# GpSimd takes over every second even conversion of the adjacency

## Chip, cores and metric

One Trainium2 chip, one of its cores. The metric is the device time of one execution in microseconds; the kernel is run several times and the median is given.

## What is computed

Two stages of graph attention over N = 4096 nodes with 64 channels, with a dense 0/1 adjacency of 4096 x 4096 int32 (64 MiB), which has few ones. Each stage: layer norm and relu, then attention; the second stage is two such layers with elu and a mixing of 0.2 of the input, followed by a product with `mlp_w`. So three attention layers in all read the same adjacency.

```python
e = leaky_relu(u[:, None] + v[None, :] + c, alpha)     # alpha 0.01, then 0.2 and 0.2
scores = jnp.where(adj > 0, e, NEG_INF)
out = softmax(scores, axis=1) @ Wh
```

## The kernel before, in words

The exponential of a leaky relu is one of two products, exp(u)exp(v) or exp(alpha u)exp(alpha v), by the sign of u + v + c. So the kernel makes only two bit masks for each pair of nodes (edge and sign positive, edge and sign negative), takes them as fp8 weights of TensorE, and multiplies them with prepared rows `Y` of exp(v)·Wh in three bf16 parts.

The rows are worked in NB = 8 blocks of 512 rows; a block goes over the 4096 columns in NG = 8 groups of 512. One block and one group are a **unit**. In every unit:

- ScalarE writes the signs of 4 column tiles, four 128x512 activations (L663), in layers 1 and 2 three of them, with the fourth on VectorE (L993);
- VectorE makes the negative mask (L1160, "mask, signs") and the positive one (L1138, "mask, room"), both 128x512 words of four packed bytes;
- TensorE does 32 matmuls (L494).

Layer 0 also brings the adjacency in. Its 64 pieces (1 MiB each, 128x2048 int32) come over the SP queue (L389) into four stages in `room`, in order, each when the piece four before it has been converted (`wait_converted`). A conversion turns a piece into bytes with one bit: piece i has pair i // 16, block parity u = i % 2 and group i % 16 // 2. Even pieces go straight to `mask` (bit 0x20), odd ones to `oddbits` (bit 0x10), and `join` ors the odd ones into the mask (L841, L844). Pieces 0 to 8 are converted in the start-up. After that piece i is converted in the unit i - AHEAD (AHEAD = 9): by ScalarE, two units later in its own order, when i % 4 = 1 (L692), else by VectorE (L832), in unit b*NG + g between the two mask operations. The join of a pair of pieces follows two units after the odd one.

Between the mask operations VectorE also does the row work of the block before, from g=1 to g=5: sums out of PSUM (L1048), scaling, the division, the residual, statistics (L1083) and then `next_h` (L1096), which waits for the reciprocal root. This root is GpSimd's (`rstd`, L557 and L559), at FACTOR_AT = 5 in its order. From block 3 on, the rows `Y` of the next layer are prepared on the side: `product` on GpSimd (L583, PRODUCT_AT = 1), `high` on ScalarE (L678), `rest` on VectorE (L926, g=4), `mid` on ScalarE (L683), `low` on GpSimd (L571, LOW_AT = 7).

GpSimd's order in a block of layer 0 is thus: product at g=1, root at g=5, low at g=7; it waits for semaphores only and has no lockstep with VectorE. In block 0 its first work is `low` of groups 5 to 7.

Of the kernel before, what the change touches and what calls it, by code (L numbers as in the profile page):

```python
# [27 lines left out]
U8 = mybir.dt.uint8  # L28
# [3 lines left out]
ALU = mybir.AluOpType  # L32
# [12 lines left out]
NB = T // BT  # L45
GT = 4
NG = T // GT
# [42 lines left out]
def build(nc, x, adj, bias0, mlp_b, w, wT, a0, lT, attn, lin_b, mlp_w, u_rows, out):  # L90
# [3 lines left out]
    with ExitStack() as ctx:  # L94
# [3 lines left out]
        def sem(name):  # L98
            return ctx.enter_context(nc.semaphore(name))
# [71 lines left out]
        shift_ready = sem("shift_ready")  # L171
        stage_read = sem("stage_read")
        stage_read_act = sem("stage_read_act")
        edges_ready = sem("edges_ready")
        act_signs = sem("act_signs")
        dve_signs = sem("dve_signs")
# [60 lines left out]
        def edges(pair, g):  # L237
            return mask[:, bass.ds(pair, 1), g * GW:(g + 1) * GW].rearrange("p o w -> p (o w)")
# [67 lines left out]
        def group_of(i):  # L306

            return i // 16, i % 2, i % 16 // 2

        def by_act(i):  # L310
            return i >= AHEAD and i % 4 == 1

        def acts_up_to(i):
            return sum(by_act(k) for k in range(i + 1))

        def wait_converted(eng, i):

            acts = acts_up_to(i)
            if by_act(i):
                eng.wait_ge(stage_read_act, acts)  # L320
            else:
                eng.wait_ge(stage_read, i + 1 - acts)

        def wait_all_converted(eng):

            wait_converted(eng, NB * NG - 1)
            eng.wait_ge(stage_read_act, acts_up_to(NB * NG - 1))

        def u_batch(layer, n):

# [44 lines left out]
        @block.sync  # L375
        def _(sp):
            for n in range(QUARTERS):
                sp.dma_start(X[:, quarter(n), :], x_v[:, quarter(n), :]).then_inc(x_in[n], 16)
            sp.dma_start(rhs[0:C, :, 0:C], w).then_inc(params_in, 16)
            sp.dma_start(rhs[C:P, :, 0:C], w).then_inc(params_in, 16)  # L380
            sp.dma_start(attn_sb[:, :], attn).then_inc(params_in, 16)
            sp.dma_start(avu[:, 0, :], a0).then_inc(params_in, 16)
            sp.dma_start(bias_sb[:, :], bias0).then_inc(params_in, 16)

            for i in range(NB * NG):
                pair, u, g = group_of(i)
                if i >= STAGES:
                    wait_converted(sp, i - STAGES)
                sp.dma_start(stage(i % STAGES), adj[(2 * pair + u) * NG + g]).then_inc(adj_in[i % STAGES], 16)  # L389

            def store(pair, u):
                for half in (0, 1) if is_last(pair, u) else (None,):
                    sp.wait_ge(x_added, shares(2, pair, u, half))
                    sp.dma_start(tiles(out_v, pair, u)[:, tt(half), :], tiles(X, pair, u)[:, tt(half), :]).then_inc(stored, 16)

            blocks(store)
            sp.wait_ge(stored, 16 * (NB + 1))
# [145 lines left out]

        @block.gpsimd
        def _(pool):
            pool.memset(ident[:, :], 0.0).then_inc(cleared, 1)
            pool.memset(ones[:, :], 1.0).then_inc(cleared, 1)
            pool.memset(minus_half[:, :], -0.5).then_inc(cleared, 1)
            pool.memset(half_one[:, :], 0.5).then_inc(cleared, 1)
            pool.wait_ge(cleared, 4)  # L550
            pool.affine_select(out=ident[:, :], in_=ident[:, :], compare_op=ALU.not_equal, fill=1.0,
                               base=0, pattern=[[-1, P]], channel_multiplier=1).then_inc(const_ready, 1)

            def rstd(n, to, var):
                pool.wait_ge(var_ready, n + 1)
                pool.sem_inc(pool_passed, 1)
                pool.tensor_scalar(to, var, EPS, None, ALU.add).then_inc(var_raised, 1)  # L557
                pool.wait_ge(var_raised, n + 1)
                pool.tensor_tensor(to, to, minus_half[:, 0:to.shape[1]], ALU.pow).then_inc(rstd_ready, 1)  # L559

            def all_tiles(t):
                return t[:, :].rearrange("p (o c) -> p o c", o=1).broadcast_to([P, T, C])

            for n in range(QUARTERS):
                t = quarter(n)
                rstd(n, small[:, 2, t], first_mv[:, t, 1])

            def low(layer, m):

                pool.wait_ge(y_mid, layer * NG + m + 1)  # L570
                pool.tensor_tensor(parts(layer, m, 2), yf[:, m % 2, :, :, :], parts(layer, m, 1), ALU.subtract).then_inc(y_built, 1)  # L571

            for m in range(EARLY):
                low(0, m)
            for layer in range(LAYERS):
                def product(m, layer=layer):

                    n = (layer + 1) * NG + m
                    pool.wait_ge(y_built, n - 1)
                    pool.wait_ge(bd_ready, (layer + 1) * QC + m + 1)  # L580
                    t = slice(m * GT, (m + 1) * GT)
                    for k in range(2):
                        last = pool.tensor_tensor(yf[:, m % 2, :, k, :], Wh[:, t, :], wide(bd[:, k, t], E1), ALU.mult)  # L583
                    last.then_inc(y_product, 1)

                for g in range(NG):
                    if EARLY <= g + 3 < NG:
                        low(layer, g + 3)
                def add(pair, u, layer=layer):
                    first = isinstance(pair, int) and pair == 0  # L590
                    for g in range(NG):
                        m = 2 * pair + u - 3
                        if layer < 2 and m >= 0 and g == PRODUCT_AT:
                            product(m)
                        if layer < 2 and m >= 0 and g == LOW_AT:
                            low(layer + 1, m)
                        if layer == 0 and g == FACTOR_AT and not (first and not u):
                            row_rstd(*before(pair, u))

                def row_rstd(pair, u, half=None):  # L600

                    rstd(QUARTERS + nth(pair, u, half), small[:, 2, tt(half)], mv[:, tt(half), 1])

                if layer == 1:
                    pool.wait_ge(x_added, shares(0, *LAST, 1))
                    pool.tensor_tensor(X[:, :, :], X[:, :, :], all_tiles(mlpb_sb), ALU.add).then_inc(x_biased, 1)
                blocks(add)
                for half in range(2):
                    if layer == 0:
                        row_rstd(*LAST, half)  # L610
# [201 lines left out]
        def _(dve):  # L812
# [161 lines left out]
            for layer in range(LAYERS):  # L974
# [135 lines left out]
                def bits(pair, u, layer=layer, rows=rows, next_h=next_h, own_signs=own_signs,  # L1110
# [30 lines left out]
                    for g in range(NG):  # L1141
# [26 lines left out]
                        i = b * NG + g + AHEAD  # L1168
                        if layer == 0 and i - JOIN_LATE < NB * NG and (i - JOIN_LATE) % 2:
                            join((i - JOIN_LATE) // 2)  # L1170
                        if layer == 0 and i < NB * NG and not by_act(i):
                            convert(i)
                        between(g, 1)
                        if not start:
# [76 lines left out]
```

## Time and profile before

| | |
|---|---|
| median of 3 runs | 724.24 us (723.97 to 724.36) |
| profiled execution | 723.46 us, span 721.4 us |
| mean granted clock of TensorE | 0.965 |
| busy in the span: TensorE, VectorE, ScalarE, GpSimd | 83%, 85%, 68%, 13% |
| chain of work that ended last | TensorE 51%, VectorE 27%, ScalarE 8%, GpSimd 4% |

Times in the profile count from the start of the span. Layer 0's units run from about 50 us to the end of its last block near 297 us; layers 1 and 2 take about 210 us each. A busy share is an average over the whole span, and the layers have different limits, so each stretch is to be read on its own. A row with a number of instructions (x4) gives the time of all together. In a timeline, the text in brackets is the idle time of the engine ahead of the row and what ended it.

### The profile page before, as it was taken

Reading aid. Unit: us, or ns where it says so; the run is one execution under the profiler, and the core shown is the slowest. Engines: PE = TensorE matmul, PEld = TensorE weight load, DVE = VectorE, ACT = ScalarE, POOL = GpSimd, SP = SyncE. Lnnn points to the kernel's source line nnn. Section 1 sums busy time; section 2 is a strip of 40 time slices with the busy share of each in tenths; the row PEclk is TensorE's granted clock in tenths of the full one; section 3 lists DMA queues with packets and bytes.
Section 4 is the critical chain, followed back from the end, with each engine's and each line's share of the span. In section 5 each row is a group of like instructions: output and inputs, shape, how many; then the busy total and the mean of one; then the engine's idle time right before and its main releaser. Section 6 shows DMA issues by size and latency. Waiting matters only on the chain.

```text
span 721.4 us, 16459 instructions
## 1 busy us (share of the span) xinstructions
PE 597.3 (83%) x6509; PEld 568.0 (79%) x6509; DVE 612.3 (85%) x1429; ACT 490.5 (68%) x875; POOL 91.0 (13%) x80
## 2 busy tenths in 40 slices
PE   3527889978878869378999999979489999999975
PEld 2326778868778758368999999968379999999965
DVE  6998999999999993798798999994699778877783
ACT  4568969979889882565667796762566676677740
POOL 5112110221321310040000111100030000000000
PEclk9999999999999999698999999999699999999999
DMA  8875798969678200000000000000000000000000
GB/s 309 297 257 235 259 344 318 323 233 373 268 292 320 105 1 17 0 16 16 16 2 16 17 16 16 2 1 17 1 16 17 24 23 16 10 23 25 9 1 15
DMA packets 16198, 76.94 MB, mean 107 GB/s; under 512 B 3002, under 2 KB 4346, under 8 KB 7930
## 3 DMA queue, kind: packets, MB, share of 16 engines
q1 hardware_dynamic: 11776, 69.34, 25.7%
q10 hardware_dynamic: 4346, 6.56, 3.2%
q8 instruction: 51, 0.84, 0.5%
q14 instruction: 25, 0.20, 0.1%
HBM read 74.79 MB, written 1.10 MB: 105 GB/s over the span
## 4 chain that ended last, share of the span: by engine, by line
PE 51%; DVE 27%; ACT 8%; issue 8%; POOL 4%; DMA 1%; SPq 1%; DVEq 0%; ACTq 0%; POOLq 0%
PE ps L494 48%; ACT signs L663 6%; DVE room L1160 3%; DVE room L1138 3%; POOL small L559 2%; DVE S L1048 2%; DVE oddbits L832 2%; PE ps L444 2%; DVE mask L832 1%; DVE yf L926 1%; DVE hn L1096 1%; DVE yf L920 1%; DVE num L1062 1%; DVE mask L844 1%; DVE S L1053 1%
## 5 line engine op out<-in xcount | busy, mean ns | idle before, releaser
L663 ACT ACTIVATE signs<-U,vc 128x512 int8<-128x512 f32 x640 | 402.3, 711 | 20.1 <-PE ps L444 7.1
L494 PE MATMUL ps<-Y,room 128*128 128x195 bf16 x4096 | 369.7, 250 | 47.9 <-DVE room L1138 42.4
L494 PEld LDWEIGHTS ps<-Y,room 128*128 128x128 fp8e4 x4096 | 353.8, 98 | 60.0 <-issue 43.4
L1160 DVE SCALAR_TENSOR_TENSOR room<-mask,signs 128x512 uint32<-128x512 uint32 x192 | 133.5, 696 | 26.1 <-issue 21.7
L1138 DVE SCALAR_TENSOR_TENSOR room<-mask,room 128x512 uint32<-128x512 uint32 x192 | 138.7, 722 | 0.8
L494 PE MATMUL ps<-room 128*128 128x195 bf16 x1024 | 97.6, 256 | 9.1 <-DVE room L1138 5.6
L494 PEld LDWEIGHTS ps<-room 128*128 128x128 fp8e4 x1024 | 91.9, 101 | 12.1 <-issue 6.4
L494 PE MATMUL ps<-Yodd,room 128*128 128x195 bf16 x1024 | 91.4, 249 | 7.0 <-DVE room L1138 6.0
L494 PEld LDWEIGHTS ps<-Yodd,room 128*128 128x128 fp8e4 x1024 | 88.6, 98 | 8.3 <-issue 4.7
L1048 DVE TENSOR_REDUCE S<-ps 128x260 f32<-128x780 f32 (+1 forms) x54 | 44.9, 874 | 35.0 <-PE ps L494 35.0
L993 DVE TENSOR_SCALAR signs<-U,nvc 128x512 uint8<-128x512 f32 x128 | 64.9, 507 | 0.0
L797 ACT ACTIVATE S<-S 128x256 f32<-128x256 f32 (+1 forms) x18 | 7.1, 395 | 61.5 <-DVE S L1069 61.5
L571 POOL TENSOR_TENSOR Y<-yf,Y 128x520 bf16<-128x520 f32 x16 | 26.4, 1648 | 173.8 <-ACT Y L683 173.8
L624 ACT ACTIVATE hT<-ps 128x256 f32<-128x256 f32 (+1 forms) x27 | 9.5, 352 | 57.0 <-PE ps L430 57.0
L832 DVE TENSOR_SCALAR mask<-room 128x2048 uint8<-128x2048 int32 x32 | 40.2, 1257 | 0.0
L683 ACT CAST Y<-yf 128x520 bf16<-128x520 f32 x16 | 10.1, 633 | 32.4 <-DVE yf L926 32.4
L583 POOL TENSOR_TENSOR yf<-Wh,bd 128x260 f32<-128x260 f32 x20 | 21.2, 1078 | 84.3 <-ACT bd L671 84.3
L692 ACT ACTIVATE oddbits<-room,half_one 128x2048 int8<-128x2048 int32 x14 | 27.9, 1994 | 0.2 <-DMA room<-adj_dram 0.2
L430 PE MATMUL ps<-ident,hn 128*128 128x128 f32 x48 | 10.2, 283 | 20.4 <-DVE hn L1096 11.2
L557 POOL TENSOR_SCALAR small<-mv 128x4 f32<-128x4 f32 (+1 forms) x9 | 3.7, 415 | 158.6 <-DVE mv L1083 158.6
L946 DVE TENSOR_TENSOR X<-X,ps 128x256 f32<-128x256 f32 (+1 forms) x27 | 10.4, 384 | 15.1 <-ACT Wh L637 8.5
L430 PEld LDWEIGHTS ps<-ident,hn 128*128 128x128 f32 x48 | 5.5, 142 | 22.2 <-issue 22.2
(115 smaller groups left out, 422.6 us busy)
## 6 DMA issues: line engine op xcount, KB each, us to landing
room<-adj_dram SPq DMA_DIRECT2D x64, 1024.0 KB, 7.2
U<-u_rows_dram ACTq DMA_DIRECT2D x24, 256.0 KB, 3.3
X<-x_dram SPq DMA_DIRECT2D x4, 256.0 KB, 4.4
out_dram<-X SPq DMA_DIRECT2D x7, 128.0 KB, 3.0
out_dram<-X SPq DMA_DIRECT2D x2, 64.0 KB, 1.6
rhs<-mlp_w_dram ACTq DMA_DIRECT2D x2, 48.0 KB, 4.8
rhs<-w_dram SPq DMA_DIRECT2D x2, 48.0 KB, 4.9
signs<-wT_dram ACTq DMA_DIRECT2D x1, 48.0 KB, 3.7
```

Source lines behind the costliest of these rows:

```text
L430: last = pe.transpose(bank(k, 0)[:, i * P:(i + 1) * P], h, ident[:, :])
L444: last = pe.matmul(bank(k, 1 + i % 2)[:, at + cols.start:at + cols.stop], turned_h(layer, pair, u)[c, i // 2 * P:(i // 2 + 1) * P], rhs[c, ...
L494: last = pe.matmul(bank(u, i)[:, k * PARTS * E1:(k + 1) * PARTS * E1], weights(s, which, jj, i), yhat(layer, j, k), start=(j == 0 and k == ...
L571: pool.tensor_tensor(parts(layer, m, 2), yf[:, m % 2, :, :, :], parts(layer, m, 1), ALU.subtract).then_inc(y_built, 1)
L583: last = pool.tensor_tensor(yf[:, m % 2, :, k, :], Wh[:, t, :], wide(bd[:, k, t], E1), ALU.mult)
L663: last = act.activation(s8[:, jj * BW:(jj + 1) * BW], urow(layer, pair, u), ACT.Sign, bias=vc[:, j:j + 1])
L692: act.activation(to.bitcast(I8), stage(i % STAGES), ACT.Sign, bias=half_one[:, :], scale=-1.0).then_inc(stage_read_act, 1)
L832: dve.tensor_scalar(to.bitcast(U8), stage(i % STAGES), 0.0, float(BIT[u]), ALU.is_gt, ALU.mult).then_inc(stage_read, 1)
L993: last = dve.tensor_scalar(s8[:, jj * BW:(jj + 1) * BW], urow(layer, pair, u), nvc[:, j:j + 1], float(BIT[0] | BIT[1]), ALU.is_lt, ALU.mult)
L1048: last = dve.tensor_reduce(S[:, t, k, :], ps[:, u, t, k * PARTS * E1:(k + 1) * PARTS * E1].rearrange("p t (q c) -> p t c q", q=PARTS), AX. ...
L1138: dve.scalar_tensor_tensor(out=slot(s, 1), in0=edges(pair, g), scalar=bit, in1=slot(s, 0), op0=ALU.bitwise_and, op1=ALU.bitwise_xor).then_ ...
L1160: dve.scalar_tensor_tensor(out=slot(s, 0), in0=edges(pair, g), scalar=bit, in1=signs[:, g % TSLOTS, :], op0=ALU.bitwise_and, op1=ALU.bitwi ...
```

## The change

GpSimd converts the pieces with i % 4 = 2 from piece 10 on (10, 14, ..., 62): 14 pieces, all even, which go to `mask`. VectorE no longer converts them. That leaves VectorE four conversions of the eight of a block, and ScalarE and GpSimd two each. GpSimd does them at g=1 and g=5 of blocks 0 to 6, ahead of what else it has in that unit: ahead of `product` at g=1 and of the root at g=5. Its waits: the piece's transfer. Whoever waits for a piece now waits for the semaphore of its converter. In block 0, and in the first block of the other layers, the three `low` of groups 5 to 7 move into the loop, to g=2 to 4, and so in layer 0 behind GpSimd's conversion of piece 10.

```diff
+        def by_pool(i):
+            return i >= AHEAD and i % 4 == 2
+
+        def by_dve(i):
+            return not by_act(i) and not by_pool(i)

         def wait_converted(eng, i):
-            acts = acts_up_to(i)
-            if by_act(i):
-                eng.wait_ge(stage_read_act, acts)
-            else:
-                eng.wait_ge(stage_read, i + 1 - acts)
+            done, by = (stage_read_act, by_act) if by_act(i) else (stage_read_pool, by_pool) if by_pool(i) else (stage_read, by_dve)
+            eng.wait_ge(done, sum(by(k) for k in range(i + 1)))
...
         @block.gpsimd
         def _(pool):
+            def convert(i):
+
+                pair, u, g = group_of(i)
+                pool.wait_ge(adj_in[i % STAGES], 16 * (i // STAGES + 1))
+                pool.tensor_scalar(edges(pair, g).bitcast(U8), stage(i % STAGES), 0.0, float(BIT[u]), ALU.is_gt, ALU.mult
+                                   ).then_inc(stage_read_pool, 1)
...
-                for g in range(NG):
-                    if EARLY <= g + 3 < NG:
-                        low(layer, g + 3)
                 def add(pair, u, layer=layer):
                     first = isinstance(pair, int) and pair == 0
                     for g in range(NG):
                         m = 2 * pair + u - 3
+                        i = (2 * pair + u) * NG + g + AHEAD
+                        if layer == 0 and i < NB * NG and by_pool(i):
+                            convert(i)
+                        if first and not u and EARLY <= g + 3 < NG:
+                            low(layer, g + 3)
                         if layer < 2 and m >= 0 and g == PRODUCT_AT:
                             product(m)
...
-                        if layer == 0 and i < NB * NG and not by_act(i):
+                        if layer == 0 and i < NB * NG and by_dve(i):
                             convert(i)
```

## Rows read from the trace of the kernel before

**Rows 1.** The page, busy time, share and instructions of each engine:

```profile
PE 597.3 (83%) x6509; PEld 568.0 (79%) x6509; DVE 612.3 (85%) x1429; ACT 490.5 (68%) x875; POOL 91.0 (13%) x80
```

**Rows 2.** Stretches: length, busy time (instructions), clock, DMA share; a block of layers 0, 1:

```profile
199.19:228.13 28.94, 23.89 (x270) 22.51 (x268) 28.26 (x61) 25.73 (x44) 6.16 (x5) 1.00 0.80 309
...
351.00:374.00 23.00, 23.00 (x271) 22.70 (x269) 18.49 (x43) 16.41 (x31) 0.61 (x1) 1.00 0.04 13
```

**Rows 3.** Timeline, VectorE, units g=0 and g=1: start, duration, operation, idle time before:

```profile
225.78 0.69 DVE L1160 SCALAR_TENSOR_TENSOR room<-mask,signs 128x512 uint32<-128x512 uint32 x1 [0.43 <-ACT signs L663]
226.39 1.22 DVE L832 TENSOR_SCALAR mask<-room 128x2048 uint8<-128x2048 int32 x1
227.53 0.68 DVE L1138 SCALAR_TENSOR_TENSOR room<-mask,room 128x512 uint32<-128x512 uint32 x1
```

**Rows 4.** Timeline, several engines, units g=4 and g=5; last row VectorE in block 1:

```profile
210.00 0.67 DVE L844 TENSOR_TENSOR mask<-mask,oddbits 128x512 uint32<-128x512 uint32 x1
210.59 0.38 DVE L1083 BATCH_NORM_AGGREGATE mv<-stats 128x2 f32<-128x6 f32 x4
...
211.46 0.69 DVE L926 TENSOR_TENSOR yf<-yf,Yodd 128x520 f32<-128x520 f32 x1
...
211.71 2.22 POOL L559 TENSOR_TENSOR small<-small,minus_half 128x4 f32<-128x4 f32 x1
...
212.19 0.64 ACT L683 CAST Yodd<-yf 128x520 bf16<-128x520 f32 x1 [3.21 <-DVE yf L926]
212.68 1.22 DVE L832 TENSOR_SCALAR mask<-room 128x2048 uint8<-128x2048 int32 x1
...
214.04 1.57 DVE L1096 TENSOR_SCALAR hn<-X,mv,small 128x64 f32<-128x64 f32 x4
...
102.63 0.98 DVE L1096 TENSOR_SCALAR hn<-X,mv,small 128x64 f32<-128x64 f32 x4 [0.50 <-POOL small L559]
```

**Rows 5.** Timeline, VectorE, block 0:

```profile
60.08 0.69 DVE L841 SCALAR_TENSOR_TENSOR mask<-oddbits,mask 128x512 uint32<-128x512 uint32 x1 [1.85 <-ACT oddbits L692]
```

**Rows 6.** Timeline, VectorE and GpSimd, where the bias is added in layer 1:

```profile
321.65 4.99 DVE L1138 SCALAR_TENSOR_TENSOR room<-mask,room 128x512 uint32<-128x512 uint32 x1
...
321.40 4.69 POOL L606 TENSOR_TENSOR X<-X,mlpb_sb 128x2048 f32<-128x2048 f32 x1
```

**Rows 7.** Timeline, GpSimd's product and VectorE beside it:

```profile
220.14 2.52 POOL L583 TENSOR_TENSOR yf<-Wh,bd 128x260 f32<-128x260 f32 x2 [5.26 <-ACT bd L671]
220.55 1.65 DVE L832 TENSOR_SCALAR mask<-room 128x2048 uint8<-128x2048 int32 x1
...
222.11 1.10 DVE L1138 SCALAR_TENSOR_TENSOR room<-mask,room 128x512 uint32<-128x512 uint32 x1
```

**Rows 8.** Transfers of the adjacency in two stretches: issues with their starts, time to landing:

```profile
L389 SPq DMA_DIRECT2D room<-adj_dram x2: 328/890/1451, 201.1 to 201.5; - x2
DMA to landing us min/median/max: 6.6/7.7/8.7
...
L389 SPq DMA_DIRECT2D room<-adj_dram x2: 328/380/432, 217.2 to 217.6; - x2
DMA to landing us min/median/max: 5.3/6.4/7.4
```

**Rows 9.** Timeline, GpSimd, `low` in block 0:

```profile
70.03 3.33 POOL L571 TENSOR_TENSOR Y<-yf,Y 128x520 bf16<-128x520 f32 x1 [2.23 <-ACT Y L683]
73.54 1.13 POOL L571 TENSOR_TENSOR Y<-yf,Y 128x520 bf16<-128x520 f32 x1 [0.17 <-ACT Y L683]
```

**Rows 10.** Timeline of TensorE, and stretches of it with the granted clock:

```profile
62.62 7.26 PE L494 MATMUL ps<-Y,room 128*128 128x195 bf16 x64 [3.57 <-issue]
...
71.86 2.90 PE L494 MATMUL ps<-Y,room 128*128 128x195 bf16 x32 [1.79 <-DVE room L1138]
...
62.00:64.00 2.00, 1.39 (x10) 0.68 1.00 418
64.00:66.00 2.00, 2.00 (x15) 0.50 0.99 418
```

More of the change, by code:

```diff
@@ L173, in build @@
         stage_read_act = sem("stage_read_act")
+        stage_read_pool = sem("stage_read_pool")
         edges_ready = sem("edges_ready")
@@ L311, in by_act @@
             return i >= AHEAD and i % 4 == 1
-        def acts_up_to(i):
-            return sum(by_act(k) for k in range(i + 1))
+        def by_pool(i):
+            return i >= AHEAD and i % 4 == 2
+        def by_dve(i):
+            return not by_act(i) and not by_pool(i)
         def wait_converted(eng, i):
-            acts = acts_up_to(i)
-            if by_act(i):
-                eng.wait_ge(stage_read_act, acts)
-            else:
-                eng.wait_ge(stage_read, i + 1 - acts)
+            done, by = (stage_read_act, by_act) if by_act(i) else (stage_read_pool, by_pool) if by_pool(i) else (stage_read, by_dve)
+            eng.wait_ge(done, sum(by(k) for k in range(i + 1)))
         def wait_all_converted(eng):
-            wait_converted(eng, NB * NG - 1)
-            eng.wait_ge(stage_read_act, acts_up_to(NB * NG - 1))
+            for done, by in ((stage_read, by_dve), (stage_read_act, by_act), (stage_read_pool, by_pool)):
+                eng.wait_ge(done, sum(by(k) for k in range(NB * NG)))
         def u_batch(layer, n):
```

## The prediction

> **What bounds the kernel now.** I read the page's totals first: DVE (VectorE) is the busiest engine, GpSimd (POOL) works 13% of the span [rows 1]. That speaks for handing work over, but a share is a mean, and the moved converts run only in layer 0. So next I cut layer 0 into its blocks by the stretches view. From 199.19 to 228.13 us a block of eight units takes 28.9 us; in it DVE works 28.3 us, ScalarE (ACT) 25.7, the TensorE (PE) 23.9, DMA 80% and POOL 6.2. A block of layer 1 takes 23 us with PE full [rows 2]. So in layer 0 DVE sets the pace, PE could take back 5 us a block and ACT about 3.
>
> Then the timeline, around the two converts that move. Write b for the block and g for its unit; convert i runs in unit i-9, so the moved ones (i = 10, 14, ..., 62) sit at g=1 and g=5 of blocks 0 to 6. At g=1 the DVE convert stands between the two mask operations and leaves no gap: from its start to the next operation's start 1.14 us pass (226.39 to 227.53). Ahead of it DVE had waited 0.43 us for ACT's signs [rows 3]. At g=5 it is different. The statistics end at 210.97, POOL's add and power make the reciprocal root out of them by 213.93, and the normalising at 214.04 waits for that; the convert of 212.68 to 213.90 lies wholly inside this wait. ACT too starts a nearly unbroken row of work from the `rest` of 211.46 (ACT had waited 3.21 us for it), and it is this row that ends in the 0.43 us of rows 3 [rows 4]. So in blocks 3 to 6 the time between g=4 and the next g=1 belongs to ACT and POOL as much as to DVE.
>
> **What the change removes.** 14 converts of DVE, 14 x 1.14 = 16.0 us of its issue time. Not all of it is on the path:
> - g=1 of blocks 1 to 6: 6 x 1.14 = 6.8 us, all on it.
> - g=5 of blocks 3 to 6: nothing; ACT's row and POOL's root are as late. Cover: ACT's work from 212.19 until it lets DVE go at 225.78 [rows 3, 4].
> - g=5 of blocks 1 and 2: no `rest` and no product there; the wait for the root behind the convert was 0.50 us [rows 4], and the root ended with the convert. I credit 0.9 each, 1.8 us.
> - Block 0: i=14 gives 1.14. i=10 gives nothing: two units later DVE stood 1.85 us waiting for ACT's convert [rows 5].
> If POOL's work were free, 6.8 + 1.8 + 1.1 = 9.8 us (rounded) would go.
>
> **What it adds.** 14 POOL instructions that read 128x2048 int32 and write uint8. No row shows this on POOL. Three bounds for its duration D: the only POOL instruction of 2048 elements has two inputs and takes 4.69 us [rows 6]; if the convert's time goes with elements that is the upper end, if it goes with what is read, half of it, 2.3 us. A third, lower one comes from the short products: two instructions of 260 elements with two inputs each hold DVE up by 0.43 us [rows 7], so 0.43/520 = 0.83 ns for each element read, or 1.7 us for 2048. I take 3.5 us, the middle of 2.3 and 4.7, as the convert reads once but also compares, multiplies and changes type.
>
> The decisive thing is what DVE does meanwhile. While POOL ran its 4.69 us add (321.40 to 326.09), the mask operation of DVE, which takes 0.69 us elsewhere, took 4.99 us: it waited 4.30 us, nearly to the end of POOL's instruction [rows 6]. The products show the same small: the convert 1.65 instead of 1.22, the mask operation 1.10 instead of 0.68 [rows 7]. So these DVE operations do not run beside a reading POOL instruction; they stand until it ends. DVE was free again at 321.65 + 4.99 - 0.69 = 325.95, 4.55 us after POOL's start; so I call the hold, counted from POOL's start, H = D - 0.15, here 3.35 us. Nearly all of DVE's work in layer 0 is of these kinds. The Trainium skill (SBUF — State Buffer, "Who interferes with whom") states it as a rule against this change: VectorE in a two-port mode, or with two SBUF inputs, and a reading GpSimd instruction lock each other out for a whole instruction. The 4.99 us row agrees; by that rule as by the row the converts are not hidden, they are swapped for longer ones.
>
> Where do they fall? Behind `low`, `product` and the root in POOL's order, and not before the transfer is in.
> - **Type A** (g=5, six blocks). Its transfer is issued at 201.5, after ACT's convert lets the queue go on, and lands 8.7 us later, at 210.2 [rows 8]. POOL is idle then, gets in when the joining operation ends at 210.67, and holds to 210.67 + H. DVE's mask operation could start at 210.97: delay H - 0.3 = 3.05 us. `rest`, and with it ACT's row, and the root, which is queued behind the convert on POOL, all move by that.
> - **Type B** (next g=1, six blocks). Issued at 217.6, lands 7.4 us later, at 225.0 [rows 8]. DVE waits for ACT until 225.78 [rows 3]; POOL holds to 225.0 + H. Delay H - 0.78 = 2.57 us, against 1.14 saved: net 1.43.
> - Block 0. i=14 comes behind the last `low`, which ends at 74.67 [rows 9], in dense DVE work: H - 1.14 = +2.2. i=10 lands in the start-up, among tiny operations, and stands ahead of the first `low` of layer 0, whose result is wanted late: 0 to 3.35, I take 0.5.
>
> Sum: 6 x (3.05 + 1.43) = 26.9, less 0.9 for each of the blocks 1 and 2 = 25.1, plus 2.7 for block 0 = +27.8 us. On the profiled execution: 721.4 of span and 2.1 around it make 723.46, so 751.3; the median of the runs, 724.24, lies 0.8 above, so **752 us**. The sum as a line in H is about 13H - 16: with D = 2.3 it is +12 (736 us), with 4.7 +44 (768 us).
>
> **What costs nothing.** The SP queue waits for conversions in order, but the transfer behind type A stands until ACT's convert ends at 217.2, later than POOL's; type B ends at 228.4, and the queue then stands for ACT's next convert, near 230. Cover gone if D passes some 6 us. The products, queued behind type B, end near 230.3, and ACT copies them at g=2, about 229.8: 0.5 us on ACT, which has more than that left once DVE is late. Moving `low(5)` to `low(7)` behind `convert(10)` costs nothing, its data is in before 54 us (DVE converted it then), and `low(5)` began at 64.55. PE loses nothing but longer pauses, priced below.
>
> **Rivals.**
> 1. *DVE isn't held.* POOL's reading with one input might let the mask operations through, or POOL might take only DVE's gaps, as the `low` did that took 3.33 us where the next took 1.13 [rows 9]. Then the 9.8 us are won: 724.2 - 9.8 = **714 us**. Against it: a waiting POOL instruction gets in at the first gap, and then holds to its end; the gaps are 0.43 us, not 3. It decides from H below 1.24 us (13H = 16), near D = 1.4, which is under every bound.
> 2. *POOL reads fast.* D = 1.7: type A +1.25, type B -0.37, in all about +4: **728 us**. For it: the short products' rate. Against it: that rate is from instructions where much of the time is not under the hold. The Trainium skill (GPSIMD Engine Reference, "Engine selection") says one-input operations go at roughly line rate, which I read as this rival; its best measured loop, 1.8 cycles an element, would be an estimated 3.1 us and +22 us. No run here shows either.
> 3. *POOL is slower than its largest row, or something joins it.* D = 6: root and product are then late too, +62: **786 us**. Part of it is PE's clock: after a pause of 3.57 us the granted clock was 0.68 and then 0.50, the lower of its two levels (1.2 GHz), for some 4 us [rows 10]. Two pauses of about 4 us a block would bring that back; 32 matmuls took 2.90 us at the high level and 7.26 for 64 there, so 1.5 us each time, 3 a block, against 33 - 24 = 9 us that PE has to spare. So alone it costs next to nothing.
> 4. *The converts move but nothing changes*, because what DVE gains at g=1 is what it loses: within 0.2%, only near H = 1.2.
>
> **How the numbers follow.** Forecast as worked out, D from 2.3 to 4.7: 0.66. Rival 1: 0.08. Rival 2, from 728 to 736: 0.10. Rival 3: 0.12. Rival 4: 0.04. A measurement of this kernel can tell about 0.2% (1.4 us) from no change. Faster 0.08, same 0.04, slower 0.88. The range goes from the middle of rival 2 to some way into rival 3: 731 to 775.
>
> **What would show it.** Right: POOL rows of some 3.5 us (2.3 to 4.7) x14 on the new line; near each a DVE mask or join operation of 3 to 5 us instead of 0.7; layer 0's blocks 1 to 6 at about 33 us instead of 28.9; layers 1 and 2 unchanged; DVE's busy time up, not down, though it has 14 instructions fewer. Wrong: mask operations that stay at 0.7 us while POOL converts; a convert of under 1.5 us; transfers that land elsewhere, beside the reductions from PSUM (1.84 us a block), which could hide 1.8 us each.

## The result, and the profile after

The changed kernel takes 780.87 us (779.66 to 782.72, 4 runs) where the kernel before takes 724.11 on the same chip: 56.8 us more, ratio 1.0794 with a 95% interval of 1.0775 to 1.0813. The forecast was 752 (731 to 775): slower, as forecast, but by twice the amount, and outside the range.

The page of the changed kernel, busy times and two of its groups (GpSimd's convert and the mask operation whose sources are mask and signs), which answer to [rows 1]:

```profile
PE 611.4 (79%) x6509; PEld 581.1 (75%) x6509; DVE 665.0 (85%) x1415; ACT 491.3 (63%) x875; POOL 192.4 (25%) x94
...
L1170 DVE SCALAR_TENSOR_TENSOR room<-mask,signs 128x512 uint32<-128x512 uint32 x192 | 158.8, 827 | 29.0 <-issue 22.4
L551 POOL TENSOR_SCALAR mask<-room 128x2048 uint8<-128x2048 int32 x14 | 108.5, 7750 | 83.0 <-DMA room<-adj_dram 83.0
```

GpSimd's convert takes 7.75 us in the mean, not 3.5 (undisturbed it is 7.1; the longer rows I read as a wait for a gap in VectorE's work). And VectorE has 14 instructions fewer but is busy 52.7 us longer. A block of layer 0 in the stretches view (the one that answers to the first of [rows 2]):

```profile
209.86:246.51 36.65, 25.53 (x266) 24.23 (x266) 34.48 (x59) 25.72 (x42) 19.49 (x8) 0.91 0.64 239
```

It takes 36.65 us instead of 28.94. VectorE works 34.5 of them, 6.2 more than before; ScalarE works as much as before; TensorE 1.6 us more, as its granted clock fell to 0.91, and it is idle for 11 us. The reductions out of PSUM, one set per block, start 34.0, 37.9, 38.0, 36.7, 36.0 and 32.7 us apart (before: 26.2, 27.2, 28.9, 28.8, 28.9, 27.8), and the first of them comes 11.9 us later. That makes 59.3 us, of which VectorE is busy 52.9 us longer and idle 6.4 us longer.

The 11.9 us ahead of the first reductions hold three converts, and the first of them, of piece 10, costs more than it looks. GpSimd and VectorE in the start-up, and the same VectorE line in the kernel before (last row):

```profile
45.41 8.08 POOL L551 TENSOR_SCALAR mask<-room 128x2048 uint8<-128x2048 int32 x1 [1.10 <-DMA room<-adj_dram]
46.80 0.14 DVE L919 TENSOR_SCALAR q<-vmax 128x1 f32<-128x1 f32 x1
46.98 6.53 DVE L920 TENSOR_SCALAR qln<-q 128x2 f32<-128x2 f32 x1
...
47.01 0.17 DVE L910 TENSOR_SCALAR qln<-q 128x2 f32<-128x2 f32 x1
```

An operation on two columns stood until GpSimd was done at 53.49. The mask operation of 61.83 in the kernel before starts at 66.10 here: piece 10 costs 4.3 us. (An operation on one column, at 46.80, ran at its usual length.)

Layer 1 gives 2.8 us back, and that is not the converts' doing. From the last reductions of layer 0 to the first of layer 1 the kernel before takes 49.3 us, the changed one 46.6. This stretch takes 48.9 to 49.3 us in the three traces with the old order of `low` (before, r1, r11) and 46.6 to 47.2 in the eleven with the moved one. The three `low` of layer 1's first block moved too, so the bias addition of [rows 6], which stood behind them, now runs ahead of them, from 362.92 to 367.55. It holds VectorE as long as before,

```profile
362.76 5.01 DVE L945 TENSOR_SCALAR Yodd<-Yodd,factor 128x780 bf16<-128x780 bf16 x2
```

but the first reductions of layer 1 then wait 0.40 us for TensorE instead of 3.05. Every run below but r1 and r11 has this gain in it.

Where the time sits in a block is plain in the timelines of GpSimd and VectorE:

```profile
204.16 7.10 POOL L551 TENSOR_SCALAR mask<-room 128x2048 uint8<-128x2048 int32 x1 [10.83 <-DMA room<-adj_dram]
211.24 1.64 POOL L591 TENSOR_TENSOR yf<-Wh,bd 128x260 f32<-128x260 f32 x2
217.92 7.84 POOL L551 TENSOR_SCALAR mask<-room 128x2048 uint8<-128x2048 int32 x1 [5.04 <-DMA room<-adj_dram]
```

```profile
204.94 4.28 DVE L1170 SCALAR_TENSOR_TENSOR room<-mask,signs 128x512 uint32<-128x512 uint32 x1 [0.55 <-ACT signs L673]
209.25 0.69 DVE L1148 SCALAR_TENSOR_TENSOR room<-mask,room 128x512 uint32<-128x512 uint32 x1
209.86 1.84 DVE L1058 TENSOR_REDUCE S<-ps 128x260 f32<-128x780 f32 x2
...
218.73 0.17 DVE L1075 RECIPROCAL small<-num 128x4 f32<-128x4 f32 x1
218.82 4.89 DVE L1148 SCALAR_TENSOR_TENSOR room<-mask,room 128x512 uint32<-128x512 uint32 x1
```

The mask operation right behind each of GpSimd's two starts takes 4.28 and 4.89 us instead of 0.69: 3.6 + 4.2 = 7.8 us lost in a block for 2 x 1.14 = 2.3 saved. But look at 209.25: the next mask operation takes its usual 0.69 us, while GpSimd works on to 211.26. The hold was not as long as the instruction. Another block shows who does wait for the rest:

```profile
140.27 5.11 DVE L1072 SCALAR_TENSOR_TENSOR num<-mean,small,num 128x65 f32<-128x65 f32 x4
145.31 3.27 DVE L842 TENSOR_SCALAR mask<-room 128x2048 uint8<-128x2048 int32 x1
148.50 0.16 DVE L1075 RECIPROCAL small<-num 128x4 f32<-128x4 f32 x1
```

There GpSimd's convert ran from 140.42 to 147.50. The four two-input operations (0.88 us together elsewhere) lost 4.2 us, and VectorE's own convert behind them 2.05 more, up to GpSimd's end.

### The profile page after: what moved, and what is told of

The parts are those of the page before. It is cut to its first block, busy times and chain, and to the rows that moved or that the text cites. A ratio compares the mean times of both kernels' runs of the same rounds, so it can differ in the third digit from the quotient of the medians.

```text
span 777.9 us, 16460 instructions
## 1 busy us (share of the span) xinstructions
PE 611.4 (79%) x6509; PEld 581.1 (75%) x6509; DVE 665.0 (85%) x1415; ACT 491.3 (63%) x875; POOL 192.4 (25%) x94
## 4 chain that ended last, share of the span: by engine, by line
PE 46%; DVE 32%; issue 9%; ACT 8%; POOL 2%; DVEq 0%; ACTq 0%; POOLq 0%
PE ps L495 44%; ACT signs L673 6%; DVE room L1170 6%; DVE room L1148 3%; DVE num L1072 2%; DVE S L1058 2%; DVE mask L842 2%; DVE oddbits L842 2%; PE ps L445 2%; DVE yf L936 1%; DVE Y L945 1%; DVE S L1063 1%; DVE num L1066 1%; DVE mask L854 1%; DVE qln L920 1%
## 5 line engine op out<-in xcount | busy, mean ns | idle before, releaser
L495 PE MATMUL ps<-Y,room 128*128 128x195 bf16 x4096 | 386.4, 256 | 87.4 <-DVE room L1148 80.4
L495 PEld LDWEIGHTS ps<-Y,room 128*128 128x128 fp8e4 x4096 | 368.0, 101 | 101.7 <-issue 81.0
L1170 DVE SCALAR_TENSOR_TENSOR room<-mask,signs 128x512 uint32<-128x512 uint32 x192 | 158.8, 827 | 29.0 <-issue 22.4
L1148 DVE SCALAR_TENSOR_TENSOR room<-mask,room 128x512 uint32<-128x512 uint32 x192 | 150.1, 782 | 1.1
L551 POOL TENSOR_SCALAR mask<-room 128x2048 uint8<-128x2048 int32 x14 | 108.5, 7750 | 83.0 <-DMA room<-adj_dram 83.0
L495 PE MATMUL ps<-room 128*128 128x195 bf16 x1024 | 93.4, 249 | 5.2 <-DVE room L1148 2.9
L495 PEld LDWEIGHTS ps<-room 128*128 128x128 fp8e4 x1024 | 88.4, 98 | 7.6 <-DVE room L1148 3.7
L1072 DVE SCALAR_TENSOR_TENSOR num<-mean,small,num 128x65 f32<-128x65 f32 x96 | 29.7, 369 | 0.2
L842 DVE TENSOR_SCALAR mask<-room 128x2048 uint8<-128x2048 int32 x18 | 27.6, 1534 | 0.0
L445 PE MATMUL ps<-rhs,hT 64*128 64x130 f32 (+1 forms) x192 | 18.4, 306 | 7.6 <-ACT hT L634 7.6
```

The lines of the kernel that those rows point to most:

```text
L445: last = pe.matmul(bank(k, 1 + i % 2)[:, at + cols.start:at + cols.stop], turned_h(layer, pair, u)[c, i // 2 * P:(i // 2 + 1) * P], rhs[c, ...
L495: last = pe.matmul(bank(u, i)[:, k * PARTS * E1:(k + 1) * PARTS * E1], weights(s, which, jj, i), yhat(layer, j, k), start=(j == 0 and k == ...
L551: pool.tensor_scalar(edges(pair, g).bitcast(U8), stage(i % STAGES), 0.0, float(BIT[u]), ALU.is_gt, ALU.mult).then_inc(stage_read_pool, 1)
L842: dve.tensor_scalar(to.bitcast(U8), stage(i % STAGES), 0.0, float(BIT[u]), ALU.is_gt, ALU.mult).then_inc(stage_read, 1)
L1072: last = dve.scalar_tensor_tensor(out=num[:, i, :], in0=mean[:, :], scalar=small[:, 0, i:i + 1], in1=num[:, i, :], op0=ALU.mult, op1=ALU.add)
L1148: dve.scalar_tensor_tensor(out=slot(s, 1), in0=edges(pair, g), scalar=bit, in1=slot(s, 0), op0=ALU.bitwise_and, op1=ALU.bitwise_xor).then_ ...
```

## The experiments

My theory (**hold**): the loss is the time that VectorE's operations stand beside a GpSimd instruction, some 4.3 us for operations with two inputs in SBUF, up to the instruction's end for one-input operations such as the converts. Rivals: **one lock** for the whole instruction; **queue**: products and roots standing behind GpSimd's converts, and pieces that come late for those who wait for them; for the length, that it is the **type** or the number of operations.

Each ratio is against the kernel before on the same chip. That kernel took 723.6 to 729.7 us from one comparison to the next, so the column "layer 0" compares traces instead: the start of the seventh set of reductions, less 255.94, where it is in the kernel before (the unchanged kernel of r11: +0.9). It leaves out what layer 1 gives back. The last column is worked out from VectorE's busy time: what it has above 595.2 us (the run with no convert in the 14 places) and above 1.22 us for each of these converts left on VectorE, divided by GpSimd's converts. The length is that of an undisturbed convert.

| run | GpSimd converts, length | us | ratio (95%) | layer 0, us | hold per convert, us |
|---|---|---|---|---|---|
| changed kernel | 14, 7.1 | 780.9 | 1.079 (1.078 to 1.081) | +59.3 | (665.0 - 595.2)/14 = 5.0 |
| r2 ghosts | 14 more, 6.7 | 798.3 | 1.098 (1.094 to 1.101) | +79.4 | (688.4 - 612.3)/14 = 5.4 |
| r3 only g=1 | 7, 7.1 | 747.8 | 1.027 (1.023 to 1.031) | +24.5 | (634.6 - 603.7)/7 = 4.4 |
| r4 only g=5 | 7, 7.1 | 750.7 | 1.031 (1.028 to 1.034) | +32.0 | (635.9 - 603.7)/7 = 4.6 |
| r5 no converts | 0 | 715.0 | 0.980 (0.978 to 0.982) | -6.5 | |
| r6 casts | 14, 1.9 | 731.5 | 1.002 (1.001 to 1.004) | +10.0 | (615.2 - 595.2)/14 = 1.4 |
| r8 product first | 14, 7.1 | 782.3 | 1.071 (1.069 to 1.074) | +58.4 | (664.0 - 595.2)/14 = 4.9 |
| r9 one operation | 14, 5.4 | 762.5 | 1.053 (1.049 to 1.056) | +39.7 | (644.1 - 595.2)/14 = 3.5 |
| r10 gated, full | 6, 7.1 | 735.5 | 1.015 (1.012 to 1.017) | +14.6 | (626.0 - 605.0)/6 = 3.5 |
| r7 gated casts | 6, 1.9 | 722.3 | 0.990 (0.988 to 0.992) | +1.9 | (606.8 - 605.0)/6 = 0.3 |
| r12 the same again | 6, 1.9 | 717.2 | 0.990 (0.988 to 0.992) | -4.7 | (606.9 - 605.0)/6 = 0.3 |

### The price by itself (r1)

The kernel before, with this behind its last addition; then three times the first form beside VectorE.

```diff
+            forms = [
+                lambda: pool.tensor_scalar(small_out, ints, 0.0, 32.0, ALU.is_gt, ALU.mult),
+                lambda: pool.tensor_scalar(small_out, ints, 32.0, None, ALU.mult),
+                lambda: pool.tensor_copy(small_out, ints),
...
+                lambda: pool.tensor_tensor(big_out.bitcast(F32), ints.bitcast(F32), more.bitcast(F32), ALU.add),
```

> The kernel before with a tail behind its last addition: GpSimd does seven forms of instruction of 2048 elements, each twice, alone; then three times the convert of the change, beside VectorE doing mask operations with two SBUF inputs, then converts (one input), then additions with one SBUF and one PSUM input. Hold theory (in the changed kernel the mask operation right after the start of GpSimd's convert went on 4.3 us later, though the convert took 7.1 us; converts of VectorE waited to its end): the convert alone takes 7.1 us; beside it the two-input operations lose about 4 us once and then go on before it ends, VectorE's converts lose about 6.5 us, the additions from PSUM nothing. Rival, one lock for the whole instruction: 6.5 us in both of the first two. Rival, dearness of the forms: if the time comes from int32, the float32 form takes under 4 us; if from two operations, the form with one takes clearly less; if from uint8 out, the forms with 4 bytes out take less.

GpSimd's timeline, two of a form in each row (the code's line in the third place):

```profile
721.06 14.28 POOL L622 TENSOR_SCALAR room<-mask 128x2048 uint8<-128x2048 int32 x2 [181.37 <-DVE X L977]
735.42 10.82 POOL L623 TENSOR_SCALAR room<-mask 128x2048 uint8<-128x2048 int32 x2
746.31 3.85 POOL L624 CAST room<-mask 128x2048 uint8<-128x2048 int32 x2
750.24 14.26 POOL L625 TENSOR_SCALAR room<-mask 128x2048 uint8<-128x2048 f32 x2
764.58 14.25 POOL L626 TENSOR_SCALAR room<-mask 128x2048 int32<-128x2048 int32 x2
778.91 14.25 POOL L627 TENSOR_SCALAR room<-mask 128x2048 f32<-128x2048 f32 x2
793.24 9.06 POOL L628 TENSOR_TENSOR room<-mask 128x2048 f32<-128x2048 f32 x2
802.52 7.08 POOL L622 TENSOR_SCALAR room<-mask 128x2048 uint8<-128x2048 int32 x1 [0.22 <-DVEq L1253]
815.55 7.08 POOL L622 TENSOR_SCALAR room<-mask 128x2048 uint8<-128x2048 int32 x1 [5.95 <-DVEq L1253]
831.82 7.08 POOL L622 TENSOR_SCALAR room<-mask 128x2048 uint8<-128x2048 int32 x1 [9.19 <-DVEq L1253]
```

And VectorE beside the last three:

```profile
802.79 12.59 DVE L1257 SCALAR_TENSOR_TENSOR mask<-mask 128x512 uint32<-128x512 uint32 x14
...
815.90 15.76 DVE L1260 TENSOR_SCALAR mask<-mask 128x2048 uint8<-128x2048 int32 x8
...
832.17 8.02 DVE L1262 TENSOR_TENSOR mask<-X,ps 128x256 f32<-128x256 f32 x24
```

The form alone takes 7.1 us whatever the types are (7.1 with int32 or float32 in, 1 or 4 bytes out). With one operation instead of two it is 5.4, as a plain cast 1.9, and the two-input addition 4.5. So my upper bound, the row of the addition in [rows 6], was no bound: comparison and multiplication with one input cost more than an addition with two.

Beside it, 14 two-input operations at a spacing of 0.60 us (8.5 us in all) took 12.6: 4.1 lost; had they stood until GpSimd's end at 809.60, it would have been 6.8. Eight of VectorE's converts at 1.13 (9.1) took 15.8: 6.6 lost, the whole of it. 24 additions with one source in PSUM took 8.0, and none of them lasted over 0.41 us: nothing lost. This fits the hold theory in all three numbers and excludes one lock for all.

### Ghost converts (r2)

```diff
+                        if layer == 0 and i < NB * NG and i % 4 == 2:
+                            pool.wait_ge(adj_in[i % STAGES], 16 * (i // STAGES + 1))
...
+                            rows_ = ident[:, :].bitcast(I32).rearrange("p (o c) -> p o c", o=1).broadcast_to([P, 15, P])
+                            pool.tensor_scalar(ghost[:, 0:15, :], rows_, 0.0, 32.0, ALU.is_gt, ALU.mult).then_inc(ghosts, 1)
```

> The kernel before, VectorE keeps all its converts; GpSimd in addition converts a constant of 1920 elements into a scratch tile at the 14 places of the change, once the same piece has landed. Nobody uses the result. Hold theory: VectorE's busy time in the changed kernel is 665.0, against 612.3 - 17.6 = 594.7 without the holds, so 70.3 us or 5.0 us a convert; 15/16 of that is +66 us at most, with a tenth hidden +59: 783 us, and VectorE's busy time about 678. Rival, late pieces (the wait of VectorE, ScalarE and SP for GpSimd's converts makes the loss): nobody waits here, only product and root stand behind it: at most +10, 734 us.

798.3 us, 70.7 more than before, with nobody waiting for what the ghosts write. It is more than the 59 expected (the hold is 5.4 us, not 4.7), and it excludes late pieces as the cause. What is left of the queue theory is the product and the root behind the convert. The product is the matter of r8. As to the root, none stood behind a convert in the trace of the changed kernel: in blocks 1 to 6 GpSimd was idle for 0.9 to 5.7 us ahead of it, until VectorE's statistics were there.

### One half and the other (r3, r4)

```diff
-            return i >= AHEAD and i % 4 == 2
+            return i >= AHEAD and i % 8 == 2      # r3; r4: i % 8 == 6
```

> The changed kernel with only the converts at g=1 (10, 18, ..., 58) on GpSimd, those at g=5 back on VectorE. Hold theory: seven holds, each about 4.05 us net as in the changed kernel (56.7 / 14): +28, 752 us. Rival, the queue on GpSimd: it is the converts at g=1 that stand ahead of the product, which ScalarE waited for up to 4.1 us: then this carries most of the loss, 770 us or more, and the other half little.

> The changed kernel with only the converts at g=5 (14, 22, ..., 62) on GpSimd, those at g=1 back on VectorE. Hold theory: +28, 752 us; a little more than with g=1 alone, as a convert taken from VectorE at g=5 of the blocks 3 to 6 saves nothing by my reading of the trace before (7 x 5.0 less 3 x 1.14 = +32, 756 us). Rival, the queue on GpSimd: under 735 us, as only the root stands behind it.

20.2 and 23.1 us by the medians, less than the 28 expected of each. But the kernel before took 727.6 us in this comparison, and both halves have layer 1's gain. In layer 0 the traces give +24.5 and +32.0, together 56.5 of the changed kernel's 59.3: the two halves nearly add up, and both carry the loss, as the hold theory has it.

Block by block the same traces price the prediction's two types. Type A (g=5): from the first to the seventh set of reductions r4 takes 27.1 us more, 4.5 for each of six converts. Type B (g=1): r3's sixth set comes 23.0 us later, less 4.3 for piece 10, 3.1 for each of six. In r4 four roots stand right behind a convert, and VectorE waits 12.9 us in all for the root in layer 0, against 3.6 in the kernel before; so a part of type A's cost is the queue, as the prediction had said.

### Product ahead of the convert (r8)

```diff
-                        if layer == 0 and i < NB * NG and by_pool(i):
-                            convert(i)
                         if first and not u and EARLY <= g + 3 < NG:
...
                             product(m)
+                        if layer == 0 and i < NB * NG and by_pool(i):
+                            convert(i)
```

> The changed kernel with the product ahead of the convert at g=1 in GpSimd's order. Hold theory: the waits of ScalarE for the product (12.4 us over four blocks) go, but VectorE's holds stay: 0 to 8 us less than the changed kernel, 1.07 or above. Rival, the queue on GpSimd makes the loss: below 1.04.

1.071 instead of 1.079, but only because the kernel before took 729.7 us in this comparison, on which more under r5. By the times themselves (782.3 against 780.9) the order on GpSimd is worth nothing, and in layer 0 the trace is 0.9 us shorter. The holds are unchanged at 4.9 us. So the product behind the convert is at most a small part of the cause.

### Nothing in their place (r5)

```diff
-                pool.tensor_scalar(edges(pair, g).bitcast(U8), stage(i % STAGES), 0.0, float(BIT[u]), ALU.is_gt, ALU.mult
-                                   ).then_inc(stage_read_pool, 1)
+                pool.memset(edges(pair, g), 0).then_inc(stage_read_pool, 1)
```

> The changed kernel, but GpSimd writes a short constant (128x512 words, no input) where it would convert; the edges of these 14 pieces are left out. So the 14 converts leave VectorE and nearly nothing comes in their place. My prediction's account: 9.8 us less than before (0.987), as the converts at g=5 of the blocks 3 to 6 lie behind ScalarE and the root anyway. Rival, all 14 count: the ghost converts cost 70.7 us where the change costs 56.7, so the converts taken away would be worth 14 to 16 us (0.979).

This kernel leaves the edges of the 14 pieces out. 715.0 us, 14.7 less than before on its chip; that is the rival's number, not my 9.8. But in this comparison (r5 to r8) the kernel before took 729.7 us, in the four others 723.6 to 727.6, and by the traces r5 is only 6.5 us shorter in layer 0 than the kernel before (7.3 than that of r11); layer 1's gain of 2.3 to 2.7 us comes on top. One thing that differs from run to run stands in the trace of r11 (GpSimd's timeline, a root in block 4), and in that of r7, which comes from the comparison with the 729.7 us (last row):

```profile
182.28 2.82 POOL L557 TENSOR_SCALAR small<-mv 128x4 f32<-128x4 f32 x1 [17.44 <-DVE mv L1083]
185.18 1.04 POOL L559 TENSOR_TENSOR small<-small,minus_half 128x4 f32<-128x4 f32 x1
...
211.86 2.81 POOL L564 TENSOR_SCALAR small<-mv 128x4 f32<-128x4 f32 x1 [10.26 <-DVE mv L1096]
```

The addition of four numbers took 2.82 us where it takes 0.47 otherwise, and VectorE's `next_h` then waited 1.32 us for the root. In r11 this happens in one block, which is 29.7 us long where its neighbour is 28.9; in r7 in all of the blocks 1 to 6 (2.2 to 2.8 us). I read it as GpSimd finding no gap: in r7 VectorE works without a pause from 211.27 to 214.58. r12 is the same kernel as r7, has 0.47 in every block, and takes 717.2 us against 722.3. So the 14.7 us are in part the kernel before having a bad place in this comparison; that it has the long addition in every block there is likely, but no trace shows it.

### A short convert (r6), and one of middle length (r9)

r6 casts and lets VectorE's join shift by five places; r9 drops the comparison. Both take the adjacency as 0 or 1.

```diff
+                pool.tensor_copy(edges(pair, g).bitcast(U8), stage(i % STAGES)).then_inc(stage_read_pool, 1)   # r6
...
+                elif by_pool(2 * n):
+                    last = dve.scalar_tensor_tensor(out=even, in0=even, scalar=5, in1=odd,
+                                                    op0=ALU.logical_shift_left, op1=ALU.bitwise_or)
...
+                pool.tensor_scalar(edges(pair, g).bitcast(U8), stage(i % STAGES), float(BIT[u]), None, ALU.mult   # r9
```

> The changed kernel with a cast from int32 to uint8 on GpSimd (1.9 us alone, against 7.1 for comparison and product) and the shift by five places in the mask operations that read it; this takes the adjacency as 0 or 1. Hold theory: the hold falls with the instruction from 4.2 to at most 1.9 us, plus nothing behind it; in the changed kernel 5.0 us of hold cost 4.05 net, 0.95 less, so 14 x (1.8 - 0.95) = +12, and by my prediction's line 13 x 1.8 - 16 = +7: 1.010 to 1.017. Rival, order and late pieces cost and not the hold: over 1.04 as before. Rival, GpSimd can win once its form is cheap: under 1.0.

> The changed kernel with GpSimd's convert as one multiplication by the bit (5.4 us alone instead of 7.1 for comparison and multiplication; this takes the adjacency as 0 or 1). Hold theory: the loss goes with the instruction. Between the cast (1.9 us alone, +1.8) and the change (7.1, +56.7) a straight line gives 10.6 us for each us of length, so +39: 1.053. Rival, the loss comes from the product and the root standing behind GpSimd's converts: it begins only where GpSimd is late and stays near the change's +56 or drops to under +10.

+1.8 us (against the 729.7 of the comparison of r5; 731.5 is 7 us above the 724.1 of the main one) and +37.3 us. So with order, places and waits unchanged, the loss follows the length of one instruction: 1.9, 5.4, 7.1 us of length make holds of 1.4, 3.5, 5.0 and losses in layer 0 of 10, 40 and 59. The 39 expected of r9 was drawn between the other two. A 1.9 us cast in all 14 places still doesn't win: it holds VectorE for 1.4 us, more than the 1.22 us of the convert that it replaces.

### Beside the reduction out of PSUM (r7, r10, r12)

Only pieces 18, 26, ..., 58, behind the product, and each waits for the mask operation after which VectorE reduces 1.84 us out of PSUM. r7 and r12 cast, r10 has the change's own convert.

```diff
-            return i >= AHEAD and i % 4 == 2
+            return i >= 18 and i % 8 == 2
...
                             product(m)
+                        if layer == 0 and i < NB * NG and by_pool(i):
+                            pool.wait_ge(pos_ready, unit(layer, pair, u, g) + 1)
+                            convert(i)
```

> Only the six converts at g=1 of the blocks 1 to 6 are on GpSimd, as casts of 1.9 us, behind the product, and they wait for the mask operation after which VectorE reads its sums out of PSUM (1.84 us, which beside GpSimd lost nothing). Hold theory: the cast falls beside an operation that it doesn't hold, so nearly all of 6 x 1.14 = 6.8 us is won, less 0.1 to 0.3 each: 5 to 6.5 us less than before (0.992). Rival, ScalarE is as late: at most 2 us less. Rival, the pieces come late to the SP queue: no gain or a loss.

> As the gated kernel with six casts (7.4 us less than before), but with the change's own convert of 7.1 us in their place. Hold theory: the reduction of 1.84 us hides the first part; then the mask operation waits to 4.2 us after the start (2.2 us), and the next convert of VectorE to the end of GpSimd's (about 1.6 us): 6 x (2.2 + 1.6 - 1.14) = +16, 1.022. Rival, the place alone makes the gain, whatever the length: no loss.

> The kernel before, unchanged, as a measure of the chip's own spread and for a trace from the same chip as the next run: ratio 1.000 within 0.002.

> The gated kernel with six casts once more. Hold theory: 0.990 to 0.992 of before again (6 x 1.14 = 6.8 us), and in the trace each of the six casts lies beside the reduction out of PSUM, with the operations behind it at their usual 0.7 us. Rival, the first gain was the chip's drift: within 0.2% of before.

r10, GpSimd and then VectorE:

```profile
207.87 7.11 POOL L551 TENSOR_SCALAR mask<-room 128x2048 uint8<-128x2048 int32 x1 [4.51 <-DVE room L1149]
```

```profile
207.69 1.84 DVE L1059 TENSOR_REDUCE S<-ps 128x260 f32<-128x780 f32 x2
209.45 3.48 DVE L1171 SCALAR_TENSOR_TENSOR room<-mask,signs 128x512 uint32<-128x512 uint32 x1
212.85 0.69 DVE L1064 TENSOR_TENSOR S<-S,ac 128x520 f32<-128x520 f32 x1
213.46 0.68 DVE L852 SCALAR_TENSOR_TENSOR mask<-oddbits,mask 128x512 uint32<-128x512 uint32 x1
214.06 1.99 DVE L843 TENSOR_SCALAR oddbits<-room 128x2048 uint8<-128x2048 int32 x1
```

This one block holds the whole mechanism. The reduction runs at its usual 1.84 us beside GpSimd. The mask operation gets going at 209.45 + 3.48 - 0.69 = 212.24, 4.4 us after GpSimd's start. Two more two-input operations run at their usual length while GpSimd still works. The next one-input convert takes 1.99 instead of 1.22 and so gets going at 214.83, when GpSimd is all but done (214.98). In layer 0 that costs 14.6 us, where 16 were expected; the ratio of 1.015 is under the expected 1.022 mainly because layer 1 gives 2.1 us back.

r12, with a cast of 1.89 us from 195.11:

```profile
195.11 1.89 POOL L551 CAST mask<-room 128x2048 uint8<-128x2048 int32 x1 [4.50 <-DVE room L1151]
```

```profile
194.96 1.84 DVE L1061 TENSOR_REDUCE S<-ps 128x260 f32<-128x780 f32 x2
196.72 0.83 DVE L1173 SCALAR_TENSOR_TENSOR room<-mask,signs 128x512 uint32<-128x512 uint32 x1
197.47 0.69 DVE L1066 TENSOR_TENSOR S<-S,ac 128x520 f32<-128x520 f32 x1
```

Of the hold 0.14 us are left. The kernel is 1.0% faster than before, in two comparisons with the same ratio, where the unchanged kernel measured against itself gives 0.9995 (0.998 to 1.001, r11). It beats both kernels, by 6.4 us less than before in r12's comparison. Not all of that is the casts'. In layer 0 r12's trace is 4.7 us shorter than that of the kernel before, and 5.5 us shorter than r11's, of the 6.8 that six converts are worth; layer 1's gain, which comes from the moved `low`, adds 2.3 to 2.7.

## Why the prediction was right or wrong

- **What bounds the kernel: right.** VectorE sets the pace of layer 0; the ghosts, whose results nobody uses, cost 70.7 us.
- **The length D: the term that failed.** "Three bounds for its duration D": 1.7, 2.3 and 4.7, of which I took 3.5. It is 7.1 us. The step that failed was to take an addition with two inputs as the upper end for a comparison and a multiplication with one. GpSimd's time goes here with the operations: cast 1.9, one operation 5.4, two 7.1. The Trainium skill (GPSIMD Engine Reference, "Engine selection") has GpSimd at roughly line rate for one input. The cast is near that; the two other forms take 2.8 and 3.7 times as long as the cast.
- **The hold: right in kind, wrong in shape.** The row of 4.99 us in [rows 6] was the right one to build on, and the loss lies where it said. But "they stand until it ends", H = D - 0.15, is not so for two-input operations: they get going 4.4 us after the start of an instruction of 7.1. It holds for one-input ones such as the converts. The addition of [rows 6] could not show this, as no one-input operation stood behind it within its time. The Trainium skill (SBUF — State Buffer, "Who interferes with whom") says that the loser blocks for the whole instruction, and that two-input instructions contend only with GpSimd's reads. The first agrees with the converts (6.6 us lost in r1) and not with the two-input operations (4.1). Reads that are over at 4.4 us and writes at 7.1 would make both numbers; that split is my reading, no row shows the reads. r5 fits it: its constants read nothing, and VectorE's busy time fell by the 14 converts (612.3 - 14 x 1.22 = 595.2) with no hold left over, but they last only 0.5 us.
- **Two errors, one against the other.** With the true D and the prediction's own rule, H would be 6.95 and the sum 13 x 6.95 - 16 = +74, far over. With the measured mean hold of 5.0 the line 13H - 16 gives +49; measured +57. So of the 29 us that the forecast was short, 21 are the hold, 5.0 instead of 3.35.
- **The other 8 us.** Piece 10 was to cost 0.5 ("0 to 3.35, I take 0.5"), because it lands among tiny operations; it cost 4.3, because `qln<-q`, an operation of two columns, was held like a large one. The rest is in the blocks 1 to 6, where VectorE was idle for 11.9 us against 4.8, mostly for ScalarE's signs and for the root; that was not in the sum. The product standing behind the convert, "0.5 us on ACT", was not it: ScalarE waited up to 4.1 us for it, but r8 without this wait is 0.9 us shorter.
- **"Layers 1 and 2 unchanged": wrong by 2.8 us.** Moving the `low` was put at nothing, with a look at layer 0 only. In layer 1 it changed the place of the bias addition.
- **Type A against type B: sound.** At the hold of 4.5 us of r3 and r4 the prediction's terms, H - 0.3 and H - 0.78 - 1.14, give 4.2 and 2.6; the traces give 4.5 and 3.1. The single places did move: in the block above the g=5 convert began at 217.92 and held the mask operation of g=3, not that of g=4.
- **What is removed, 9.8 us: too much for layer 0.** The traces give 6.5 to 7.3. With layer 1's gain it is 9.2 to 9.6, near 9.8 by luck.
- **Rival 3** named the direction and its cause, a D above the largest row (D = 6: 786 us), with a chance of 0.12; the range stopped short of it. That its number is near the measured one is luck: it rests on D = 6 and on a late root and product, where D was 7.1, the hold shorter, and neither of the two cost much.
- **The clock.** The mean granted clock fell from 0.965 to 0.936, and TensorE had 11 us idle in a block, so it cost nothing that the traces show.

## What to carry to other kernels

An engine at 13% is not free hands if its instructions hold up those of the one at 98%: price what it does to the neighbour's operations, not only what it takes off them. Bound an unseen instruction only by rows of the same form, or measure the form alone first; here a cast and a compare-and-multiply of the same size differ by 3.7 times. When a change comes with a small reordering, look for its effect everywhere it applies, and compare traces stage by stage, so that its gain isn't put down to the rest. And where the neighbour has a stretch that loses nothing beside GpSimd (here a reduction out of PSUM, 1.84 us with and without), a short GpSimd instruction gated to that stretch holds almost nothing: six casts in layer 0 won 4.7 to 5.5 us of 6.8.

## What I had not expected

- The hold has two lengths in one GpSimd instruction of 7.1 us: about 4.4 us for two-input operations, 7 for one-input converts, none for operations with a source in PSUM.
- Even tiny operations stand: `num<-S`, 128x260, took 4.73 us instead of 0.42 beside a convert (4.3 lost), and, two rows on, with GpSimd still at work until 111.68, a one-input operation of four columns took 1.81 instead of 0.16:

```profile
104.65 4.73 DVE L1066 TENSOR_TENSOR num<-S 128x260 f32<-128x260 f32 x1
109.30 0.68 DVE L1148 SCALAR_TENSOR_TENSOR room<-mask,room 128x512 uint32<-128x512 uint32 x1
109.91 1.81 DVE L1068 TENSOR_SCALAR small<-num 128x4 f32<-128x4 f32 x1
```

- It seems to work the other way too: GpSimd's addition of four numbers took 2.82 us instead of 0.47 where VectorE's work had no gap, in one block of r11 and in six of r7, and with it one and the same kernel takes 722.3 or 717.2 us.
